# GpSimd's context split, the part that the high half leaves over, cut into twelve instructions of one key tile in place of four of three

## The chip, the cores and the metric

The kernel runs on one core of a Trainium2 chip. The metric is the device time of the whole program in microseconds. Five engines run side by side, each through its own list of instructions in order, and meet only through semaphores: TensorE (PE, matmuls and transposes; PEld is its weight load), VectorE (DVE), ScalarE (ACT), GpSimd (POOL) and SyncE (SP, which here only starts transfers).

## What is computed

One decoder block over 8 sequences of 56 tokens with 128 features, in float32:

```
x = layernorm(x + favor_attention(x))            # 16 heads of 8, 32 random features each, + bias
x = layernorm(x + cross_attention(x, ctx_768))   # 16 heads of 64; context (8, 1500, 96); + bias
x = layernorm(x + ffn(x))                        # silu(gate) * up, hidden 384, integer weights / 127

cross_attention:  q = x Wq;  k = ctx Wk;  v = ctx Wv      per head
                  out = softmax(q k^T / 8) v Wo + bo
```

Nearly all the work is in the cross attention. The kernel does not form `k` and `v`: it folds `Wk` into the queries and `Wv Wo` into one matrix for each head, so that each sequence has 896 queries (16 heads of 56) of 96 features against 1500 context rows of 96 features, and the weighted sum of the context rows is turned by the folded matrix at the end.

## The kernel before

**Split numbers.** The large products run in a reduced float32 format (`fp32r`). To keep the precision, each operand is held as a high half and what it leaves over: `ct_hi` and `ct_lo` (the context, features on partitions), `cn_hi` and `cn_lo` (the context, key rows on partitions), `q_hi` and `q_lo` (queries), `p_hi` and `p_lo` (exponentials). A product is three matmuls: high times high, low times high, high times low.

**Tiling.** The 1500 keys of a sequence are 12 key tiles of 125 (KT = 12, KP = 125). The 896 queries are two halves of 448. For each of the 12 tiles TensorE forms the scores (`sc`), ScalarE takes the exponential twice (`p_full`, L769, and `p_hi`, L774), VectorE subtracts them (`p_lo`, L1017), and two tiles later TensorE adds the tile into the sums (`acc`).

**The next sequence is prepared during this one.** In each sequence's loop of 12 tiles the table `ring_plan` places extra TensorE work in four places of each tile: 4 groups of transposes of the next context, 21 matmuls that find each query's largest score (`max`, L1327) and one transpose of the maxima. They use two PSUM buffers in turn (`mx`). VectorE reads each `max` buffer with a reduction (`max_part`, L1000) and so frees it. TensorE may begin the matmul of a slot when the slot two before has been freed. The matmuls stand under L1232, the line of the helper that issues them.

**What GpSimd does.** In the main loop, for each next sequence in this order: it forms `q_lo` (L554, four instructions of 224 columns on 96 partitions), scales the sums of the sequence before (`u_norm`, L573, four instructions of 224 elements on 96 partitions, behind a transfer), and then forms `cn_lo = ctx_nat - cn_hi` (`split_context`, L558 to L566) on 125 partitions: 12 tiles of 96 features. This last one waits for the context's landing and for ScalarE's `cn_hi` (L728, after tile 4), and its last instruction counts `nat_ready` up by one. TensorE waits for `nat_ready` before the first sums of a sequence, and the transfer queue before it overwrites `ctx_nat`. For every second sequence two `rstd` instructions (L580) of the output's layer norms follow.

**The set-up.** Before the loop the self attention and the first queries are computed, each engine by an order written out by hand (`PE_SETUP`, `ACT_SETUP`, `DVE_SETUP`, `POOL_SETUP`). There GpSimd calls `split_context(0, 0)` first, then `keys_eps(0)` (L527: adds a small constant to the key features `phi` of sequence pair 0), the first two of `ffn_values` (L543), `keys_eps(1)` and `keys_eps(2)`, `ffn_values(2)` and `keys_eps(3)`. TensorE's `key_values(j)`, the matmuls `sc<-v_masked,phi`, wait for `keys_eps(j)`.

After the set-up the loop is work(0), three rounds of two sequences, and work(7), so `split_context` runs eight times: once in the set-up and seven times beside a sequence.

Of the kernel before, what the change touches and what calls it, by code (L numbers as in the profile page):

```python
# [21 lines left out]
F32 = mybir.dt.float32  # L22
F32R = mybir.dt.float32r
I32 = mybir.dt.int32
ALU = mybir.AluOpType
# [13 lines left out]
C, NCTX = 96, 1500  # L39
KT, KP = 12, 125  # L40
# [41 lines left out]
def program(nc, x, ctx_in, sWq, sWk, sWv, sWo, sbo, proj, xWq, xWk, xWv, xWo, xbo, w_gate, w_up, w_down, out):  # L82
    with ExitStack() as stack:
        def sb(name, shape, dt=F32):
            return stack.enter_context(nc.sbuf_tensor(name, shape, dt))
# [37 lines left out]
        ctx_nat = sb("ctx_nat", [KP, 2, KT, C])  # L123
        cn_hi = [sb("cn_hi0", [KP, KT, C + 1], F32R)]
        cn_lo = [sb("cn_lo0", [KP, KT, C + 1], F32R)]
# [344 lines left out]
        def _(pool):  # L470
# [87 lines left out]
            def split_context(b, par):  # L558
                pool.wait_ge(ctx_landed[par], 16 * landing(b, par))
                pool.wait_ge(nathi_ready, b + 1)  # L560
                pool.sem_inc(pool_waited, 1)
                for n in range(4):
                    tiles = slice(KT // 4 * n, KT // 4 * (n + 1))
                    last = pool.tensor_tensor(cn_lo[par][:, tiles, 0:C], ctx_nat[:, par, tiles],  # L564
                                              cn_hi[par][:, tiles, 0:C].bitcast(F32), ALU.subtract)
                last.then_inc(nat_ready, 1)  # L566

            def normalize(b, par):
# [13 lines left out]
            def landing(b, par):  # L582

                if isinstance(b, int):
                    return b // 2 + 1
                return landing_of[0]
# [8 lines left out]
            bias_x()  # L595
            key_ones()
            split_context(0, 0)
            keys_eps(0)
            ffn_values(0)
# [17 lines left out]
            after(pool, "pool", "ones1")  # L617
            split_queries(1, 1)
            split_context(1, 1)

            with pool.Fori(0, 3) as k:
                landing_of[0] = k + 2
                split_queries(2 * k + 2, 0)
                normalize(2 * k, 0)
                split_context(2 * k + 2, 0)
                split_queries(2 * k + 3, 1)
                normalize(2 * k + 1, 1)
                split_context(2 * k + 3, 1)
                rstd(k, 0, "ve")
                rstd(k, 1, "ve3")  # L630
# [1092 lines left out]
```

## Time and profile before

| | |
|---|---|
| device time, median of 3 runs | 382.64 us (382.54 to 383.35) |
| the profiled execution | 382.97 us, of which the span of its instructions is 381.2 us |
| granted TensorE clock | 0.999 of full speed |
| busy: PE, PEld | 366.4 us (96%), 303.7 us (80%) |
| busy: DVE, ACT, POOL | 274.0 us (72%), 226.3 us (59%), 107.9 us (28%) |
| `cn_lo` split, L564 | 32 instructions, 29.8 us, mean 959 ns |

The busy time of an engine is the union of its instructions' spans. A row such as `x4` in a timeline is four instructions that follow one another, with the time from the first's start to the last's end. Two instructions on one engine overlap a little in the records, as the next starts before the last write of the one before is through. "Idle before" is time in which the engine had nothing running, and the name behind it is what ended it. The sequences of the loop take some 38 us each.

### The profile page before, as it was taken

Reading aid. Unit: us, or ns where it says so; the run is one execution under the profiler, and the core shown is the slowest. Engines: PE = TensorE matmul, PEld = TensorE weight load, DVE = VectorE, ACT = ScalarE, POOL = GpSimd, SP = SyncE. Lnnn points to the kernel's source line nnn. Section 1 sums busy time; section 2 is a strip of 40 time slices with the busy share of each in tenths; the row PEclk is TensorE's granted clock in tenths of the full one; section 3 lists DMA queues with packets and bytes.
Section 4 is the critical chain, followed back from the end, with each engine's and each line's share of the span. In section 5 each row is a group of like instructions: output and inputs, shape, how many; then the busy total and the mean of one; then the engine's idle time right before and its main releaser. Section 6 shows DMA issues by size and latency. Waiting matters only on the chain.

```text
span 381.2 us, 6652 instructions
## 1 busy us (share of the span) xinstructions
PE 366.4 (96%) x2069; PEld 303.7 (80%) x2069; DVE 274.0 (72%) x443; ACT 226.3 (59%) x324; POOL 107.9 (28%) x165
## 2 busy tenths in 40 slices
PE   7889998999999999999999999999999999999994
PEld 6669745788887888888878888888888888888883
DVE  1468784997699679687897697768986896644422
ACT  1386557665865676356765864466667763576710
POOL 7485502030306121404160306013523060003000
PEclk9999999999999999999999999999999999999999
DMA  7710001000011002000020011000200000001000
GB/s 189 195 61 3 3 0 55 7 0 2 1 42 57 3 0 69 31 2 0 5 92 0 0 40 58 0 0 0 97 0 0 10 27 0 0 11 46 0 2 7
DMA packets 8470, 10.63 MB, mean 28 GB/s; under 512 B 2820, under 2 KB 6460, under 8 KB 8452
## 3 DMA queue, kind: packets, MB, share of 16 engines
q1 hardware_dynamic: 7310, 9.30, 8.0%
q10 hardware_dynamic: 1142, 1.09, 1.1%
q8 instruction: 11, 0.18, 0.2%
q14 instruction: 7, 0.06, 0.0%
HBM read 10.08 MB, written 0.25 MB: 27 GB/s over the span
## 4 chain that ended last, share of the span: by engine, by line
PE 85%; issue 5%; DMA 4%; DVE 2%; ACT 1%; SPq 1%; POOL 0%; DVEq 0%; POOLq 0%
PE sc L1232 34%; PE acc L1232 32%; PE mx L1232 16%; DMA ctx_nat<-in_ctx_dram 3%; PE mx L1317 2%; DVE max_part L1000 1%; SPq L426 1%; DMA q_hi<-max_row 1%; ACT p_full L769 0%; DVE p_lo L1017 0%; PE sc L1465 0%; ACT cn_hi L728 0%; ACT ct_hi L721 0%; PE sc L1542 0%; ACT p_hi L774 0%
## 5 line engine op out<-in xcount | busy, mean ns | idle before, releaser
L769 ACT ACTIVATE p_full<-sc 125x896 f32<-125x896 f32 x95 | 87.4, 920 | 104.7 <-PE sc L1232 104.5
L1017 DVE TENSOR_TENSOR p_lo<-p_full,p_hi 125x896 fp32r<-125x896 f32 x95 | 109.8, 1156 | 18.8 <-ACT p_hi L774 17.6
L1000 DVE TENSOR_REDUCE max_part<-mx 128x1 f32<-128x500 f32 x147 | 96.0, 672 | 17.2 <-PE mx L1232 15.5
L774 ACT ACTIVATE p_hi<-sc 125x896 fp32r<-125x896 f32 x95 | 86.7, 912 | 0.0
L1232 PE MATMUL acc<-p_hi,cn_hi 125*97 125x448 f32 x192 | 72.6, 378 | 0.0
L1232 PE MATMUL sc<-q_hi,ct_hi 97*125 97x448 f32 x192 | 72.2, 376 | 0.2 <-DMA q_hi<-max_row 0.2
L1232 PE MATMUL sc<-q_hi,ct_lo 96*125 96x448 f32 x192 | 70.7, 368 | 0.0
L1232 PE MATMUL sc<-q_lo,ct_hi 96*125 96x448 f32 x192 | 70.2, 365 | 0.0
L1232 PE MATMUL acc<-p_lo,cn_hi 125*97 125x448 f32 x192 | 70.1, 365 | 0.0
L1232 PE MATMUL acc<-p_hi,cn_lo 125*97 125x448 f32 x192 | 70.1, 365 | 0.0
L1232 PE MATMUL mx<-ct_hi,q_hi 96*128 96x500 f32 x154 | 61.7, 401 | 2.6 <-DVE max_part L1000 2.0
L554 POOL TENSOR_TENSOR q_lo<-q_all,q_hi 96x224 fp32r<-96x224 f32 x32 | 29.8, 960 | 68.9 <-DVE q_hi L1075 67.1
L573 POOL TENSOR_TENSOR u_norm<-u,rsum_all 96x224 f32<-96x224 f32 x28 | 20.1, 746 | 90.4 <-DMA rsum_all<-rsum_dram 90.4
L1232 PEld LDWEIGHTS sc<-q_hi,ct_hi 97*125 97x125 f32 x192 | 35.6, 186 | 5.2 <-DMA q_hi<-max_row 0.5
L1232 PEld LDWEIGHTS sc<-q_hi,ct_lo 96*125 96x125 f32 x192 | 36.1, 188 | 4.3
L1232 PEld LDWEIGHTS sc<-q_lo,ct_hi 96*125 96x125 f32 x192 | 36.0, 188 | 3.4
L1232 PEld LDWEIGHTS acc<-p_hi,cn_lo 125*97 125x97 f32 x192 | 31.4, 164 | 8.8
L1232 PEld LDWEIGHTS mx<-ct_hi,q_hi 96*128 96x128 f32 x154 | 28.9, 188 | 10.6 <-DVE max_part L1000 4.4
L1232 PEld LDWEIGHTS acc<-p_lo,cn_hi 125*97 125x97 f32 x192 | 31.1, 162 | 7.8
L1232 PEld LDWEIGHTS acc<-p_hi,cn_hi 125*97 125x97 f32 x192 | 31.3, 163 | 4.7 <-issue 0.2
L564 POOL TENSOR_TENSOR cn_lo<-ctx_nat,cn_hi 125x288 fp32r<-125x288 f32 x32 | 29.8, 959 | 16.8 <-issue 13.1
L580 POOL TENSOR_TENSOR rstd<-ve,minus_half 128x1 f32<-128x1 f32 x8 | 4.4, 550 | 81.4 <-DVE ve L1033 81.4
(235 smaller groups left out, 383.4 us busy)
## 6 DMA issues: line engine op xcount, KB each, us to landing
ctx_nat<-in_ctx_dram SPq DMA_DIRECT2D x8, 562.5 KB
rsum_all<-rsum_dram SPq DMA_DIRECT2D x7, 336.0 KB, 2.9
wq_nat<-in_L_xattn_Wq_dram ACTq DMA_DIRECT2D x1, 512.0 KB, 5.8
wo_nat<-in_L_xattn_Wo_dram SPq DMA_DIRECT2D x1, 512.0 KB, 9.7
wk_nat<-in_L_xattn_Wk_dram ACTq DMA_DIRECT2D x1, 384.0 KB, 7.3
wv_nat<-in_L_xattn_Wv_dram SPq DMA_DIRECT2D x1, 384.0 KB, 8.7
x_sb<-in_x_dram SPq DMA_DIRECT2D x2, 112.0 KB
ffn_int<-in_L_ffn_w_gate_dram SPq DMA_DIRECT2D x1, 192.0 KB, 7.1
```

The lines of the kernel that those rows point to most:

```text
L426: sp.dma_start(dst[:], bias.rearrange("(a d) -> a d", a=1).broadcast_to([128, D])).then_inc(bias_landed, 16)
L554: last = pool.tensor_tensor(q_lo[par][:, cols], q_all[:, b, cols], q_hi[par][0:C, cols].bitcast(F32), ALU.subtract)
L564: last = pool.tensor_tensor(cn_lo[par][:, tiles, 0:C], ctx_nat[:, par, tiles], cn_hi[par][:, tiles, 0:C].bitcast(F32), ALU.subtract)
L573: last = pool.tensor_tensor(u_norm[:, heads, par, 0:S], u[0:C, :].rearrange("c (h i) -> c h i", h=H)[:, heads], rsum_all[:].rearrange("c ( ...
L580: pool.tensor_tensor(rstd2[:], ve2[:], minus_half[:, 0:1], ALU.pow).then_inc(rstd_ready, 1)
L769: act.activation(p_full[t % 2][:].rearrange("k (s q) -> k s q", s=2), sc[t % 2][0:KP, :, 0:QH], ACT.Exp)
L774: act.activation(p_hi[t % 3][:].rearrange("k (s q) -> k s q", s=2), sc[t % 2][0:KP, :, 0:QH], ACT.Exp).then_inc(phi_ready, 1)
L1000: dve.tensor_reduce(max_part[:, j, c:c + 1], mx[at % 2][:, 0:KC], AX.X, ALU.max).then_inc(mx_freed, 1)
L1017: dve.tensor_tensor(p_lo[t % 3][:], p_full[t % 2][:], p_hi[t % 3][:].bitcast(F32), ALU.subtract).then_inc(plo_ready, 1)
L1232: return pe.matmul(dst, lhsT, rhs, start=start, stop=stop, skip_group_check=True)
L1317: last = pe.transpose(mx[unit % 2][0:C, KP * n:KP * n + KP], ctx_nat[:, par, 3 * unit + n], ident[0:KP, 0:KP])
```

## The change

The loop over four groups of three key tiles in `split_context` becomes a loop over twelve tiles. The elements, the operation and the waits are the same; the last instruction still counts `nat_ready`.

```diff
-                for n in range(4):
-                    tiles = slice(KT // 4 * n, KT // 4 * (n + 1))
-                    last = pool.tensor_tensor(cn_lo[par][:, tiles, 0:C], ctx_nat[:, par, tiles],
-                                              cn_hi[par][:, tiles, 0:C].bitcast(F32), ALU.subtract)
+                for n in range(KT):
+                    last = pool.tensor_tensor(cn_lo[par][:, n, 0:C], ctx_nat[:, par, n],
+                                              cn_hi[par][:, n, 0:C].bitcast(F32), ALU.subtract)
                 last.then_inc(nat_ready, 1)
```

On GpSimd in the set-up, from the bias of `x` on, the list of instructions changes so (L564 is L563 after it, and 125x3x96 is three key tiles, 125x96 one):

```order
 L533 TENSOR_TENSOR x_sb<-x_sb,sbo_sb 128x512
 L522 MEMSET ct_hi 1x1500
-L564 TENSOR_TENSOR cn_lo<-ctx_nat,cn_hi 125x3x96 x4
+L563 TENSOR_TENSOR cn_lo<-ctx_nat,cn_hi 125x96 x12
 L527 TENSOR_SCALAR phi<-phi 128x512
 L543 TENSOR_SCALAR ffn_nat<-ffn_int 128x384 x2
```

Four instructions ahead of the first `keys_eps` (L527) have become twelve; the rest of the list stands as it stood.

On GpSimd in the loop, the first of a round's two sequences, from the scaling of the last sums to the next `q_lo` (ISA and REGISTER_ALU are the sequencer's own):

```order
-L569 ISA
-L573 TENSOR_TENSOR u_norm<-u,rsum_all 96x4x56 x4
+L568 ISA
+L572 TENSOR_TENSOR u_norm<-u,rsum_all 96x4x56 x4
 L559 ISA
-L564 TENSOR_TENSOR cn_lo<-ctx_nat,cn_hi 125x3x96 x4
+L563 TENSOR_TENSOR cn_lo<-ctx_nat,cn_hi 125x96 x12
 L546 REGISTER_ALU
 L554 ISA
```

The four of `cn_lo` behind `u_norm` have become twelve in the same place. No instruction moves on any other engine.

## Rows read from the trace of the kernel before

**Rows 1.** The page: busy time, and the chain of work that ended last.

```profile
PE 366.4 (96%) x2069; PEld 303.7 (80%) x2069; DVE 274.0 (72%) x443; ACT 226.3 (59%) x324; POOL 107.9 (28%) x165
PE 85%; issue 5%; DMA 4%; DVE 2%; ACT 1%; SPq 1%; POOL 0%; DVEq 0%; POOLq 0%
```

**Rows 2.** Two stretches: start:end, length, busy us (instructions) by engine, PE clock.

```profile
25.30:42.00 16.70, 16.62 (x201) 15.16 (x200) 13.89 (x46) 10.41 (x25) 9.51 (x10) 1.00 0.01 2
62.00:363.40 301.40, 298.63 (x1544) 252.79 (x1544) 230.17 (x339) 191.49 (x247) 77.20 (x90) 1.00 0.06 21
```

**Rows 3.** Waits: engine, line, releaser: us in total, times, longest.

```profile
PE mx L1232 <- DVE max_part L1000: 2.0, 5, 0.5
```

**Rows 4.** Timeline of DVE, the third sequence of the loop: start, us, instruction.

```profile
149.63 1.08 DVE L1017 TENSOR_TENSOR p_lo<-p_full,p_hi 125x896 fp32r<-125x896 f32 x1
152.74 2.12 DVE L1017 TENSOR_TENSOR p_lo<-p_full,p_hi 125x896 fp32r<-125x896 f32 x1
```

**Rows 5.** Timeline of POOL, the same place.

```profile
152.54 0.67 POOL L573 TENSOR_TENSOR u_norm<-u,rsum_all 96x224 f32<-96x224 f32 x1
153.18 0.73 POOL L564 TENSOR_TENSOR cn_lo<-ctx_nat,cn_hi 125x288 fp32r<-125x288 f32 x1
153.87 1.61 POOL L564 TENSOR_TENSOR cn_lo<-ctx_nat,cn_hi 125x288 fp32r<-125x288 f32 x1
```

**Rows 6.** Timeline of PE: the gap there, and the one of the second sequence.

```profile
155.50 0.50 PE L1232 MATMUL mx<-ct_hi,q_hi 96*128 96x500 f32 x1 [0.48 <-DVE max_part L1000]
119.18 0.49 PE L1232 MATMUL mx<-ct_hi,q_hi 96*128 96x500 f32 x1 [0.36 <-DVE max_part L1000]
```

**Rows 7.** The sixth sequence, where PE has no gap: DVE, POOL, PE.

```profile
273.53 1.52 DVE L1017 TENSOR_TENSOR p_lo<-p_full,p_hi 125x896 fp32r<-125x896 f32 x1
273.44 0.66 POOL L573 TENSOR_TENSOR u_norm<-u,rsum_all 96x224 f32<-96x224 f32 x1
275.70 0.50 PE L1232 MATMUL mx<-ct_hi,q_hi 96*128 96x500 f32 x1
```

**Rows 8.** Two-operand instructions of POOL: duration ns min/median/max.

```profile
L554 POOL TENSOR_TENSOR q_lo<-q_all,q_hi x32: 655/667/1953, 44.2 to 292.1; 96x224 fp32r<-96x224 f32 x32
L564 POOL TENSOR_TENSOR cn_lo<-ctx_nat,cn_hi x32: 720/762/1616, 20.4 to 312.6; 125x288 fp32r<-125x288 f32 x32
L533 POOL TENSOR_TENSOR x_sb<-x_sb,sbo_sb x1: 1267/1267/1267, 14.0 to 14.0; 128x512 f32<-128x512 f32 x1
```

**Rows 9.** Timeline of POOL: four copies of 8 elements; the set-up around the first split.

```profile
7.13 0.57 POOL L497 COPY proj_wide<-proj_sb 32x8 f32<-32x8 f32 x4
20.41 2.86 POOL L564 TENSOR_TENSOR cn_lo<-ctx_nat,cn_hi 125x288 fp32r<-125x288 f32 x4 [3.71 <-ACT cn_hi L728]
23.35 1.50 POOL L527 TENSOR_SCALAR phi<-phi 128x512 f32<-128x512 f32 x1
...
31.78 1.50 POOL L527 TENSOR_SCALAR phi<-phi 128x512 f32<-128x512 f32 x1
```

**Rows 10.** Timeline of PE in the set-up: the first and the last key_values.

```profile
25.32 1.11 PE L1232 MATMUL sc<-v_masked,phi 128*128 128x72 f32 x8
34.02 1.01 PE L1232 MATMUL sc<-v_masked,phi 128*128 128x72 f32 x8
```

**Rows 11.** The second p_lo beside a split: second sequence, then first, DVE and PE.

```profile
120.30 1.21 DVE L1017 TENSOR_TENSOR p_lo<-p_full,p_hi 125x896 fp32r<-125x896 f32 x1
121.44 0.67 DVE L1000 TENSOR_REDUCE max_part<-mx 128x1 f32<-128x500 f32 x1
123.63 0.39 PE L1232 MATMUL mx<-ct_hi,q_hi 96*128 96x500 f32 x1
82.15 2.06 DVE L1000 TENSOR_REDUCE max_part<-mx 128x1 f32<-128x500 f32 x3
83.11 0.39 PE L1232 MATMUL mx<-ct_hi,q_hi 96*128 96x500 f32 x1
```

**Rows 12.** Timeline of POOL, the first instruction behind a split in the loop.

```profile
161.66 0.55 POOL L580 TENSOR_TENSOR rstd<-ve,minus_half 128x1 f32<-128x1 f32 x1 [4.77 <-DVE ve L1033]
```

## The prediction

> **What bounds the kernel now.** The page comes first [rows 1]: TensorE (PE) is busy 96% of the span, the chain that ended last is 85% PE, and GpSimd (POOL) is busy 28% with 0% of that chain. GpSimd's time counts only where it holds up something that PE waits for. The stretches come next [rows 2]: PE is busy for 298.63 of 301.40 us in the loop and for 16.62 of 16.70 us in the set-up from 25.3 to 42.0 us, both at full clock. So the loop has 2.8 us to give, and most of it has one name in the list of waits: a `max` matmul waits for VectorE's reduction five times, 2.0 us in all, the longest 0.5 [rows 3].
>
> Why that reduction is late is in the timeline [rows 4 to 6]. A `p_lo` undisturbed takes 1.08 us. The one at 152.74 takes 2.12. GpSimd is then in the last of `u_norm` (until 153.21) and goes on into the first piece of `cn_lo` (153.18 to 153.91). `p_lo` ends at 154.86, 0.95 after that end; the second piece takes 1.61 us instead of some 0.75 and ends 0.62 after `p_lo`. Each stood still for the other: `p_lo` waited for two GpSimd instructions, 1.04 us, then GpSimd waited for it. Behind `p_lo` stand the reductions, and PE idles 0.48 us at 155.50. At 119.18 the same picture gives 0.36 us, and there are five such gaps. In the sixth sequence `p_lo` came 0.09 us behind the start of the last `u_norm`, waited for it alone (1.52 - 1.08 = 0.44 us), and PE had no gap [rows 7]. Gap and wait give PE's tolerance: 1.04 - 0.48 = 0.56 us. Beyond that it pays one for one.
>
> The Trainium skill ("SBUF — State Buffer", the section on SBUF's two sides) says the same as a rule: VectorE with two SBUF inputs and GpSimd take one shared port pair as an exclusive lock for the whole instruction. By that rule a shorter GpSimd instruction is a shorter wait, and the stalls above agree with it.
>
> **How long a piece of one tile takes.** No row shows a two-operand instruction of 96 elements. By the medians [rows 8], 288 elements take 0.762 us, 224 take 0.667 and 512 take 1.267.
> - From 288 and 512 a further element costs 0.505 / 224 = 2.25 ns, so 96 take 0.762 - 192 x 2.25 ns = 0.33 us. That is the low end.
> - From 224 and 288 it costs 0.095 / 64 = 1.48 ns, so 96 take 0.48 us. That is the high end.
> - A copy of 8 elements starts every 0.13 us [rows 9] (0.57 us for four, of which the last takes 0.18, the rest being three spacings), and with 96 x 2.25 = 0.22 us for the elements this gives 0.35, and a second operand adds something.
>
> I take the middle, 0.40 us a piece, with the next starting 0.04 earlier as now: 0.36 us apart (low 0.29, high 0.44).
>
> **The set-up: a cost.** The first split runs from 20.41 to 23.27 us [rows 9], with no `p_lo` beside it. Twelve pieces take 11 x 0.36 + 0.40 = 4.36 us and end at 24.77, 1.50 later. Behind it in GpSimd's list stand `keys_eps(0)` (23.35 to 24.85), `ffn_values`, and the other `keys_eps`, nearly without gaps to 33.28, so all of them are later by 1.50. PE's first `key_values` starts at 25.32 [rows 10] and could have started at 24.90, so it takes 1.50 - 0.42 = 1.08 us of that. The last `keys_eps` would end at 34.78, and PE's last `key_values`, at 34.02 now, would come at 35.10 by then, so that it and the ones between cost nothing more. As PE is full from there to 42 us [rows 2], nothing absorbs the 1.08. Low end: 11 x 0.29 + 0.33 = 3.52, later by 0.66, cost 0.24. High end: 11 x 0.44 + 0.48 = 5.3, later by 2.4, cost 2.0.
>
> **The loop: a gain.** Of seven splits beside a sequence, five have the gap. If `p_lo` still waits for the last `u_norm` and one piece, it is let in 0.73 - 0.40 = 0.33 us earlier. Four gaps of about 0.37 shrink to 0.04, and the one of 0.48 to 0.15. That is 5 x 0.33 = 1.65 us back for PE, which is the bound up to 363 us. Low piece: 0.40 earlier, and the gaps all but close, -1.88. High piece: 0.25 earlier, -1.25. A loss here needs a mechanism; it is the third rival.
>
> **What costs nothing.** A batch is now 1.5 us longer and meets a second `p_lo` in mid-run. That one now waits 1.21 - 1.08 = 0.13 us and could wait a whole piece, 0.40. In the second sequence the next matmul that needs a reduction behind it is at 123.63, and the reduction ends at 122.11 [rows 11]: 1.5 us of cover. In the first sequence the reductions behind the second `p_lo` begin at 82.15, the first ends about 0.67 later, and the matmul that needs it is at 83.11: 0.29 us of cover against 0.27 more of waiting. A third `p_lo`, some 3 us on, would meet at most the last piece. TensorE needs `nat_ready` only in the next sequence, and the transfer queue waits for it behind later events. The `rstd` instructions have 4.77 us of idle time ahead of them [rows 12].
>
> **Sum.** +1.08 - 1.65 = -0.57 us. The profiled execution took 382.97 us (span 381.2 and 1.8 around it), which gives 382.4. It lies 0.33 above the median of the runs, so for the median I say 382.64 - 0.57 = 382.1 us.
>
> **Rivals.**
> 1. Pieces are cheap (0.33 us): +0.24 - 1.88 = -1.64, so 381.0 us. For it: the copies' small fixed part [rows 9] and the longer of the two baselines. Against it: the slope between 224 and 288 elements is far flatter, and so a larger fixed part.
> 2. Pieces are dear (0.48 us): +2.0 - 1.25 = +0.75, so 383.4 us. For it: that same slope. Against it: 96 and 125 partitions may not compare, and the 512-element row then asks for more than the slope gives.
> 3. The other side, slower: the port isn't passed on between short pieces. The place is the edge from `u_norm` to `cn_lo`. There GpSimd's next instruction got ahead of a `p_lo` that had come 0.20 us into the one before [rows 4, 5]. `u_norm` uses 96 partitions and `cn_lo` 125, so the part of GpSimd that serves the last 29 is idle during `u_norm` and can begin `cn_lo` early. With short pieces it can be several ahead. If `p_lo` loses two rounds of 0.36 to them, the wait is what it was and the loop gives nothing: +1.08, so 383.7 us. From three rounds on each of the five gaps grows by 0.36, another 1.8 us. Against it: at 153.91 `p_lo`, already waiting, was let in ahead of the second piece, and its turn should come before the second short piece too.
>
> The Trainium skill ("GPSIMD Engine Reference", the section on instruction dispatch) speaks for this third rival: consecutive GpSimd instructions are no barrier between its cores, each starts the next as soon as its own share is done. By that rule alone the last cores could run well ahead; whether the port goes with them no row here shows.
>
> **How the numbers follow.** Chances: the forecast 0.42 (its own range 381.5 to 382.8), cheap pieces 0.20, dear pieces 0.14, the port not passed on 0.12. The remaining 0.12 is for what the set-up's order does when GpSimd shifts under VectorE, either way. The range of 8 in 10 takes in rival 1 with a little more, rival 2, and the edge of rival 3: 380.9 to 383.6. A measurement here tells about 0.2%, 0.77 us, from no change: faster is under 381.87, slower over 383.41. Faster is rival 1 and a third of the forecast, with a little of the rest: 0.37. Slower is rival 3 and half of rival 2, with a little of the rest: 0.20. Same: 0.43.
>
> **What would show it.** The spacing of `cn_lo` in the set-up, 0.36 us, and its last end near 24.8. The first `key_values` of PE near 26.4. The `p_lo` behind `u_norm` at about 1.7 us rather than 2.0 to 2.1. PE's waits for `max_part` at 0.3 us rather than 2.0. It is wrong if the spacing lies outside 0.29 to 0.44, if those `p_lo` still take 2 us, or if PE in the set-up doesn't move with GpSimd.

## The result, and the profile after

The changed kernel takes 380.09 us (median of 12 runs, 379.12 to 382.02); the kernel before took 383.20 us beside it (12 runs). The ratio of the two is 0.9918, with a 95% interval of 0.9897 to 0.9939: 0.8% faster, 3.1 us, where 0.57 us had been forecast. It lies below the low end of the stated range, 380.9. The profiled execution took 380.05 us, and its span went from 381.2 to 378.2 us.

The page of the changed kernel first: busy time by engine, and the chain of work that ended last.

```profile
PE 365.5 (97%) x2069; PEld 305.0 (81%) x2069; DVE 269.1 (71%) x443; ACT 226.2 (60%) x324; POOL 122.4 (32%) x229
PE 89%; DMA 4%; issue 2%; ACT 2%; SPq 1%; POOL 1%; DVE 1%; POOLq 0%; DVEq 0%; ACTq 0%
```

GpSimd is busy for 14.5 us more than in [rows 1], VectorE for 4.9 us less. In the chain "issue" went from 5% to 2% and PE from 85% to 89%. GpSimd's pieces, in the view of the tile `cn_lo` of the changed kernel (duration in ns, min/median/max):

```profile
L563 POOL TENSOR_TENSOR cn_lo<-ctx_nat,cn_hi x96: 341/382/1265, 20.2 to 312.6; 125x96 fp32r<-125x96 f32 x96
```

A piece takes 0.38 us, where 0.40 had been taken [rows 8]. The edge from `u_norm` to `cn_lo` in the third sequence, timelines of the changed kernel, DVE, POOL and PE (start, duration, instruction):

```profile
152.50 1.33 DVE L1016 TENSOR_TENSOR p_lo<-p_full,p_hi 125x896 fp32r<-125x896 f32 x1
152.21 0.67 POOL L572 TENSOR_TENSOR u_norm<-u,rsum_all 96x224 f32<-96x224 f32 x1
152.84 1.24 POOL L563 TENSOR_TENSOR cn_lo<-ctx_nat,cn_hi 125x96 fp32r<-125x96 f32 x1
154.42 0.37 PE L1231 MATMUL sc<-q_lo,ct_hi 96*125 96x448 f32 x1
154.62 0.39 PE L1231 MATMUL mx<-ct_hi,q_hi 96*128 96x500 f32 x1
154.85 0.37 PE L1231 MATMUL sc<-q_hi,ct_hi 97*125 97x448 f32 x1
```

`p_lo` comes 0.29 us into the last `u_norm` (0.20 us before [rows 4, 5]), and it takes 1.33 us instead of 2.12. The moment at which it comes is not what changed: in the five sequences with a gap it was 0.20 to 0.30 us into the last `u_norm`, and in the changed kernel it is 0.29 to 0.30 in all six. It ends at 153.83, 0.95 after the end of `u_norm` at 152.88: it waited for `u_norm` and for no piece of `cn_lo` at all. The first piece stood still for it (1.24 us). PE has no gap before the `max` matmul, and in the list of waits the two lines by which PE or its weight load waits for `max_part` [rows 3] have gone.

In the set-up, the changed kernel's timelines of POOL and PE:

```profile
20.21 4.05 POOL L563 TENSOR_TENSOR cn_lo<-ctx_nat,cn_hi 125x96 fp32r<-125x96 f32 x12 [2.63 <-ACT cn_hi L727]
24.34 1.50 POOL L527 TENSOR_SCALAR phi<-phi 128x512 f32<-128x512 f32 x1
25.89 0.33 PE L1231 MATMUL sc<-v_masked,phi 128*128 128x72 f32 x1 [0.70 <-POOL phi L527]
```

The batch is 4.05 us long rather than 2.86 [rows 9], and PE now waits 0.70 us for `keys_eps(0)`.

Where the time went is seen best by cutting the span at two instructions of PE, the first score matmul of the loop and the first matmul that spreads the last reciprocals. They are, for the kernel before and then for the changed one:

```profile
61.88 0.47 PE L1232 MATMUL sc<-q_hi,ct_hi 97*125 97x448 f32 x1 [0.23 <-DMA q_hi<-max_row]
363.56 0.34 PE L1232 MATMUL acc<-ident,last_recip 112*96 112x112 f32 x1
```

```profile
62.45 0.47 PE L1231 MATMUL sc<-q_hi,ct_hi 97*125 97x448 f32 x1 [0.23 <-DMA q_hi<-max_row]
360.56 0.34 PE L1231 MATMUL acc<-ident,last_recip 112*96 112x112 f32 x1
```

The loop went from 301.68 to 298.11 us, 3.57 less, and it begins 0.57 us later. This loop length is the steadiest measure here: the set-up before it moves by up to 2 us between profiles with the landing of the context (the first `cn_lo` starts between 19.7 and 21.7 us in the profiles of this document).

### The profile page after: what moved, and what is told of

It is laid out like the page before. It is cut to its first block, busy times and chain, and to the rows that moved or that the text cites. A ratio compares the mean times of both kernels' runs of the same rounds, so it can differ in the third digit from the quotient of the medians.

```text
span 378.2 us, 6716 instructions
## 1 busy us (share of the span) xinstructions
PE 365.5 (97%) x2069; PEld 305.0 (81%) x2069; DVE 269.1 (71%) x443; ACT 226.2 (60%) x324; POOL 122.4 (32%) x229
## 4 chain that ended last, share of the span: by engine, by line
PE 89%; DMA 4%; issue 2%; ACT 2%; SPq 1%; POOL 1%; DVE 1%; POOLq 0%; DVEq 0%; ACTq 0%
PE sc L1231 36%; PE acc L1231 33%; PE mx L1231 16%; DMA ctx_nat<-in_ctx_dram 3%; PE mx L1316 2%; SPq L426 1%; DMA q_hi<-max_row 1%; ACT p_full L768 0%; POOL phi L527 0%; ACT v_masked L645 0%; ACT cn_hi L727 0%; ACT ct_hi L720 0%; PE sc L1541 0%; ACT p_hi L773 0%; PE sc L1438 0%
## 5 line engine op out<-in xcount | busy, mean ns | idle before, releaser
L1016 DVE TENSOR_TENSOR p_lo<-p_full,p_hi 125x896 fp32r<-125x896 f32 x95 | 105.2, 1107 | 18.8 <-ACT p_hi L773 17.6
L1231 PE MATMUL mx<-ct_hi,q_hi 96*128 96x500 f32 x154 | 60.9, 396 | 0.7 <-ACT ct_hi L720 0.7
L563 POOL TENSOR_TENSOR cn_lo<-ctx_nat,cn_hi 125x96 fp32r<-125x96 f32 x96 | 44.4, 495 | 15.7 <-issue 13.1
```

Of the source, the lines that this page charges most:

```text
L563: last = pool.tensor_tensor(cn_lo[par][:, n, 0:C], ctx_nat[:, par, n], cn_hi[par][:, n, 0:C].bitcast(F32), ALU.subtract)
L1016: dve.tensor_tensor(p_lo[t % 3][:], p_full[t % 2][:], p_hi[t % 3][:].bitcast(F32), ALU.subtract).then_inc(plo_ready, 1)
L1231: return pe.matmul(dst, lhsT, rhs, start=start, stop=stop, skip_group_check=True)
```

## Why five small gaps were worth 3.3 us

The gaps that the kernel before shows add to 1.95 us, but the loop gave 3.57. The kernel before at the same edge, timeline of PE:

```profile
154.66 0.37 PE L1232 MATMUL sc<-q_lo,ct_hi 96*125 96x448 f32 x1
155.50 0.50 PE L1232 MATMUL mx<-ct_hi,q_hi 96*128 96x500 f32 x1 [0.48 <-DVE max_part L1000]
155.84 0.37 PE L1232 MATMUL sc<-q_hi,ct_hi 97*125 97x448 f32 x1
```

From start to start, the `max` matmul follows its predecessor by 0.84 us here and by 0.20 in the changed kernel (154.42 to 154.62), and the next one follows by 0.34 instead of 0.23. The edge costs 0.64 + 0.11 = 0.75 us, not the 0.48 of the record. The "idle before" is counted from the recorded end of the instruction before, and that record (0.37 us) reaches 0.16 us beyond the point at which the next matmul starts when nothing is in its way. Counted by starts, the four smaller gaps are worth 0.63 to 0.64 each, the five together 3.29 us. The first and the sixth sequence, which show no gap at all in the kernel before, give 0.17 and 0.12 more. That is 3.58, which is the loop's difference to 0.01 us.

The first sequence's 0.17 has another origin than the rest. The split beside it, `split_context(1, 1)`, has no `u_norm` ahead of it: GpSimd had been idle for 13.1 us. The `p_lo` that comes then waits for one piece in both kernels, so here the length of the piece counts (the kernel before, then the changed one):

```profile
77.72 1.51 DVE L1017 TENSOR_TENSOR p_lo<-p_full,p_hi 125x896 fp32r<-125x896 f32 x1
78.29 1.17 DVE L1016 TENSOR_TENSOR p_lo<-p_full,p_hi 125x896 fp32r<-125x896 f32 x1
```

## The experiments

Each kernel was timed beside the kernel before on the same chip. L numbers are those of each kernel. "Loop" is the length between the two PE instructions above in its profile; "`p_lo`" is the one beside or behind the last `u_norm` instructions, in the second to seventh sequence.

| kernel | ratio to before (95% interval) | loop, us | `p_lo`, us |
|---|---|---|---|
| before | | 301.7 | 2.0 to 2.1 in five, 1.5 in one |
| changed | 0.9918 (0.9897 to 0.9939) | 298.1 | 1.31 to 1.33 |
| twelve pieces in the set-up only | 1.0019 (0.9994 to 1.0044) | 301.6 | 2.0 in five, 1.5 in one |
| twelve pieces in the loop only | 0.9905 (0.9874 to 0.9937) | 298.1 | 1.32 to 1.33 |
| 1, 2, 3, 3, 3 tiles | 1.0097 (1.0067 to 1.0128) | 304.8 | 2.2 to 2.9 |
| four of three, with a wait | 0.9905 (0.9875 to 0.9934) | 298.3 | 1.32 to 1.41 |
| 96 partitions, then 29 | 0.9927 (0.9897 to 0.9956) | 298.4 | 1.32 to 1.33, 1.54 in one |
| six of two | 0.9913 (0.9886 to 0.9941) | 298.1 | 1.31 to 1.35 |
| 1, 1, 1, 3, 3, 3 tiles | 1.0322 (1.0251 to 1.0393) | 308.4 | 3.0 to 3.1 |
| 3, 3, 3, 2, 1 tiles | 1.0024 (0.9984 to 1.0065) | 302.2 | 2.0 to 2.1 in six |
| six of two, `u_norm` in eight | 0.9972 (0.9936 to 1.0008) | 302.0 | 1.9 to 2.3 |
| twelve of one, `u_norm` in eight | 0.9864 (0.9792 to 0.9937) | 298.1 | 1.12 to 1.18 |

**Set-up and loop apart.** The pieces' sizes depend on whether the split is the set-up's (`b` is the integer 0); first only the set-up in twelve:

```diff
+                at = 0
+                for count in ([1] * 12 if isinstance(b, int) and b == 0 else [3] * 4):
+                    tiles = slice(at, at + count)
+                    at += count
```

> Only the split in the set-up is cut into twelve pieces; the seven in the loop stay at four pieces of three tiles. Theory (two separate effects): the set-up costs PE what the first key_values starts later, 0.6 to 0.8 us, and the loop's five gaps of 0.36 to 0.48 us before a max matmul stay. The time is 0.6 to 0.8 us above the kernel before (ratio 1.001 to 1.003). Rival (the twelve pieces of the set-up shift the phase between GpSimd and VectorE for the whole loop, and that is where the gaps went): the gaps are gone here too, and the time is about 3 us below the kernel before.

```profile
26.36 0.33 PE L1234 MATMUL sc<-v_masked,phi 128*128 128x72 f32 x1 [0.64 <-POOL phi L527]
153.79 2.02 DVE L1019 TENSOR_TENSOR p_lo<-p_full,p_hi 125x896 fp32r<-125x896 f32 x1
```

(The timelines of PE and DVE.) The wait for `keys_eps(0)` is there, and so are the five gaps and the loop's old length. The ratio's interval holds the 1.001 to 1.003 expected, and 1 as well: the times alone don't show the cost, the PE rows do (`key_values` comes 0.72 us later than before, counted from the first `acc<-wo_nat,wvT` matmul). Then the opposite, `[3] * 4` in the set-up and `[1] * 12` in the loop:

> The set-up's split stays at four pieces of three tiles; the seven in the loop are twelve pieces of one. Theory: all of the gain and none of the cost: 3.5 to 4 us below the kernel before (ratio 0.990 to 0.991), 0.6 to 0.8 us below the changed kernel; first key_values of PE at its old place near 25.3 us, the five gaps gone. Rival (phase from the set-up): the gaps are back in part, the time is within 1 us of the kernel before.

The median is 379.35 us against 383.55, the loop 298.06 us, `key_values` at 25.52 us with no wait. The first theory held: the two parts are separate, and all of the gain is in the loop.

**Only the first piece short.** In the loop `[1, 2, 3, 3, 3]`:

> In the loop the split is cut into pieces of 1, 2, 3, 3 and 3 tiles, the set-up's stays at four of three. Theory (only the first piece behind u_norm matters, since GpSimd is inside it or has begun it when the p_lo comes): that p_lo takes 1.3 to 1.4 us as in the changed kernel, the five gaps are gone, and the time is 3 to 4 us below the kernel before, like the kernel with twelve pieces in the loop alone. Rival (every border between pieces counts, as VectorE is let in only if several come soon): most of the gain is missing, the time is less than 1.5 us below the kernel before.

Neither came about: 3.5 us slower than before. Timelines of DVE and POOL, third sequence:

```profile
155.20 2.22 DVE L1019 TENSOR_TENSOR p_lo<-p_full,p_hi 125x896 fp32r<-125x896 f32 x1
154.91 0.67 POOL L575 TENSOR_TENSOR u_norm<-u,rsum_all 96x224 f32<-96x224 f32 x1
155.54 3.22 POOL L566 TENSOR_TENSOR cn_lo<-ctx_nat,cn_hi 125x96 fp32r<-125x96 f32 x4
```

`p_lo` ends at 157.42. Counting back the 0.95 us that it took above from the end of its wait, it was let in at 156.47, behind two pieces, and in two sequences behind three. The first piece is the same short one as in the changed kernel, yet the port wasn't free before it. What comes later in GpSimd's list decides what happens here.

**A wait at the border.** Four pieces of three tiles, as before:

```diff
+                if not isinstance(b, int):
+                    pool.wait_ge(unorm_ready, b)
                 for n in range(4):
```

> The pieces stay four of three tiles, but in the loop GpSimd waits before the first one until the last u_norm has counted its semaphore, that is until all of GpSimd is through with it. Theory (the part of GpSimd that serves partitions 96 to 124 is idle in u_norm, begins the long first piece of cn_lo early, and so the port stays with GpSimd across the border): with the wait it can't begin early, the p_lo gets the port at the end of u_norm, takes 1.3 to 1.5 us in place of 2.0 to 2.1, and the time is 2.5 to 3.5 us below the kernel before. Rival (short pieces let VectorE in because the piece itself is short, wherever it begins): p_lo still waits for u_norm and a long piece, takes 2.0 us or more, and the time is that of the kernel before or up to 0.5 us above.

```profile
152.66 1.33 DVE L1019 TENSOR_TENSOR p_lo<-p_full,p_hi 125x896 fp32r<-125x896 f32 x1
152.37 0.67 POOL L575 TENSOR_TENSOR u_norm<-u,rsum_all 96x224 f32<-96x224 f32 x1
153.12 1.46 POOL L566 TENSOR_TENSOR cn_lo<-ctx_nat,cn_hi 125x288 fp32r<-125x288 f32 x1
```

The theory held. With the long pieces and one wait, `p_lo` is let in at the end of `u_norm`, and the loop is as short as with twelve pieces, to 0.2 us. That rest is the first sequence, where no `u_norm` stands ahead of the split and `p_lo` still takes 1.51 us. So behind `u_norm` the length of a piece is not what the gain needs.

**No work for the idle part.** The wait could also have helped by opening a moment between two instructions. So the pieces stay long and without a wait at the border, but leave the upper partitions for later:

```diff
+                for rows in ([slice(0, KP)] if isinstance(b, int) and b == 0 else [slice(0, 96), slice(96, KP)]):
+                    for n in range(4):
...
+                        last = pool.tensor_tensor(cn_lo[par][rows, tiles, 0:C], ctx_nat[rows, par, tiles],
+                                                  cn_hi[par][rows, tiles, 0:C].bitcast(F32), ALU.subtract)
                 last.then_inc(nat_ready, 1)
+                pool.wait_ge(nat_ready, b + 1)
```

> The seven splits of the loop are four pieces of three tiles on partitions 0 to 95 and then four of three tiles on partitions 96 to 124, with a wait for their own completion behind the last; the set-up's split is as before. So the piece behind u_norm is a long one, but has no work for the part of GpSimd that serves partitions 96 to 124 and is idle in u_norm. Theory (that idle part begins the next piece early and so keeps the port across the border): it has nothing to begin, the p_lo behind u_norm waits for u_norm alone, 1.3 to 1.4 us, no gap of PE before a max matmul there, time 2.5 to 4 us below the kernel before (other gaps may come, as the batch is twice as many instructions). Rival (GpSimd's own queue runs one instruction ahead across this border, whatever the partitions; only a wait at the border or a short piece mends that): p_lo takes 2.0 to 2.1 us, five gaps, time as before or above it.

```profile
154.93 1.33 DVE L1019 TENSOR_TENSOR p_lo<-p_full,p_hi 125x896 fp32r<-125x896 f32 x1
154.63 0.67 POOL L575 TENSOR_TENSOR u_norm<-u,rsum_all 96x224 f32<-96x224 f32 x1
155.26 1.58 POOL L565 TENSOR_TENSOR cn_lo<-ctx_nat,cn_hi 96x288 fp32r<-96x288 f32 x1
```

(The wait behind the last piece stands behind the set-up's split as well.) The theory held again. An instruction of 288 elements directly behind `u_norm` lets `p_lo` in first when it covers 96 partitions as `u_norm` does, and gets ahead of it when it covers 125 [rows 4, 5]. So what takes the port on is most likely the part of GpSimd that has nothing to do in `u_norm`. This agrees with the Trainium skill ("GPSIMD Engine Reference", the section on instruction dispatch): consecutive GpSimd instructions are no barrier between its cores.

**Sizes.** Pieces of two tiles, `[2] * 6` in the loop:

> In the loop six pieces of two tiles, the set-up as before. Theory (a piece holds the port until its end, and the p_lo loses one round at the border): a piece takes about 0.53 us, p_lo 1.08 + 0.24 + 0.5 = 1.8 us, PE's stall before the max matmul shrinks from 0.53 to about 0.3 us, the time is 1 to 1.5 us below the kernel before. Rival (with two or more tiles in a piece GpSimd keeps the port for several pieces, as with pieces of 1, 2, 3, 3, 3 tiles, where p_lo lost two or three rounds): p_lo takes 2.2 us or more, the time is 1 us or more above the kernel before. Second rival (a piece shorter than u_norm's is enough): p_lo takes 1.3 to 1.4 us and the time is 3.5 to 4 us below.

```profile
152.03 1.35 DVE L1019 TENSOR_TENSOR p_lo<-p_full,p_hi 125x896 fp32r<-125x896 f32 x1
152.40 1.41 POOL L566 TENSOR_TENSOR cn_lo<-ctx_nat,cn_hi 125x192 fp32r<-125x192 f32 x1
```

`p_lo` takes 1.31 to 1.35 us and the loop is 298.1: my theory (a round lost at the border) and the first rival fell, the second rival held. Then `[1, 1, 1, 3, 3, 3]`:

> In the loop pieces of 1, 1, 1, 3, 3 and 3 tiles, the set-up as before. Theory (the idle part of GpSimd runs ahead through the pieces during u_norm, and what it is in at the end of u_norm decides; with 1, 2, 3, 3, 3 that was the piece of two): behind three short pieces it is still in a short one, p_lo takes 1.3 to 1.4 us behind u_norm, and the time is 3 to 4 us below the kernel before. Rival (any long piece soon behind the border spoils it, since the idle part gets into it): p_lo takes 2 us or more, the time is that of the kernel before or above it.

```profile
154.51 3.14 DVE L1019 TENSOR_TENSOR p_lo<-p_full,p_hi 125x896 fp32r<-125x896 f32 x1
154.32 0.67 POOL L575 TENSOR_TENSOR u_norm<-u,rsum_all 96x224 f32<-96x224 f32 x1
154.95 0.39 POOL L566 TENSOR_TENSOR cn_lo<-ctx_nat,cn_hi 125x96 fp32r<-125x96 f32 x1
155.92 0.77 POOL L566 TENSOR_TENSOR cn_lo<-ctx_nat,cn_hi 125x288 fp32r<-125x288 f32 x1
158.29 0.50 PE L1234 MATMUL mx<-ct_hi,q_hi 96*128 96x500 f32 x1 [1.50 <-DVE max_part L1002]
```

(Timelines of DVE, POOL and PE; two more short pieces lie between the two `cn_lo` rows.) The rival held: `p_lo` waits through `u_norm`, three short pieces and the first long one, in all six sequences, and PE stands still for 1.37 to 1.50 us. Its first three pieces are those of the changed kernel. The four timed runs took 390.3 to 397.7 us. The profile is of the shortest, and its loop is 6.7 us longer than before; why the others took longer still was not looked into. And `[3, 3, 3, 2, 1]`:

> In the loop pieces of 3, 3, 3, 2 and 1 tiles, the set-up as before: the first piece is the long one again. Theory (the border behind u_norm decides, not the number of pieces): p_lo takes 2.0 to 2.1 us there, the five gaps are as before, time within 0.8 us of the kernel before. Rival (more and shorter pieces anywhere in the batch help): the time is 1 us or more below.

```profile
152.27 2.04 DVE L1019 TENSOR_TENSOR p_lo<-p_full,p_hi 125x896 fp32r<-125x896 f32 x1
```

The theory held, with a gap in all six sequences: more or shorter pieces as such are worth nothing.

**What fits all of these.** This account is inferred from the kernels above; no record shows the parts of GpSimd one by one. The idle part takes the pieces of `cn_lo` while the rest of GpSimd is still in `u_norm`, about one for each `u_norm` instruction, which come every 0.63 us. With pieces shorter than that (0.33 or 0.52 us from start to start) it has always finished and waits when a `u_norm` instruction ends, and the port is free for VectorE. With pieces of 0.72 it falls behind and is still in one when `u_norm` ends. Then the rest joins in with the first piece and the port isn't given back until, at the end of some piece, the idle part happens to have nothing left or to be between two pieces. With four of three it runs out of pieces first, and one is lost. With long pieces behind short ones it is in the long ones while the rest does the short ones, and two to four are lost.

This says that `u_norm`'s instructions matter as much as the pieces. So `u_norm` was cut into eight (112 elements, 0.38 us apart), with pieces of two and then of one:

```diff
-                for n in range(4):
-                    heads = slice(H // 4 * n, H // 4 * (n + 1))
+                for n in range(8):
+                    heads = slice(H // 8 * n, H // 8 * (n + 1))
```

> u_norm is cut into eight instructions of two heads (112 elements) in place of four, and the loop's split is six pieces of two tiles; the set-up as before. Theory (the part of GpSimd that is idle in u_norm takes one piece of cn_lo with each u_norm instruction; if a piece is longer than a u_norm instruction it falls behind and still holds the port when u_norm ends): a u_norm instruction now comes every 0.37 us or so and a piece of two takes 0.5, so it is behind, and the p_lo that comes beside the last u_norm instructions loses the border and the first piece: it takes 2.0 to 2.4 us, PE stalls before the max matmul in most sequences, time within 1 us of the kernel before or above it. Rival (what counts is the piece alone, and a piece of two is short enough, as it was with four u_norm instructions): p_lo takes 1.1 to 1.4 us and the time is 3 to 4 us below the kernel before.

```profile
152.31 2.34 DVE L1019 TENSOR_TENSOR p_lo<-p_full,p_hi 125x896 fp32r<-125x896 f32 x1
152.10 1.59 POOL L575 TENSOR_TENSOR u_norm<-u,rsum_all 96x112 f32<-96x112 f32 x4
153.65 1.42 POOL L566 TENSOR_TENSOR cn_lo<-ctx_nat,cn_hi 125x192 fp32r<-125x192 f32 x1
```

> As the last one, with u_norm in eight instructions, but the loop's split in twelve pieces of one tile. Theory (as there): a piece of one, 0.33 us, is no longer than a u_norm instruction, the idle part keeps up, the port is free at the ends of u_norm: p_lo takes 1.1 to 1.4 us and the time is 3 to 4 us below the kernel before. Rival (eight u_norm instructions spoil it by themselves, whatever the pieces): p_lo takes 1.8 us or more, and the time is like that of the kernel with pieces of two.

```profile
151.45 1.18 DVE L1019 TENSOR_TENSOR p_lo<-p_full,p_hi 125x896 fp32r<-125x896 f32 x1
151.25 2.05 POOL L575 TENSOR_TENSOR u_norm<-u,rsum_all 96x112 f32<-96x112 f32 x3
```

The pieces of two that were short enough beside `u_norm` in four lose again beside `u_norm` in eight: in this sequence `p_lo` passes three ends of `u_norm` instructions before it gets the port, and PE has six gaps. With pieces of one it gets the port at the first end. That is the theory's main point. It also speaks against a simpler rival, that only the step from a 96-partition to a 125-partition instruction keeps the port: the ends passed here lie between two `u_norm` instructions of 96 partitions each, before the recorded start of any `cn_lo`, and the two kernels differ only in the size of the later pieces. One detail failed: with pieces of two, `p_lo` came in at the end of `u_norm` and not one piece later.

**The changed kernel and the best version on one chip.** The version has the set-up's split as before, the loop's in twelve, and `u_norm` in eight; it is the kernel of the table's last row.

> The changed kernel once more, beside the next one on one chip. All theories: 3 to 3.5 us below the kernel before, ratio 0.991 to 0.992, span about 378.2 us.

> The version that the experiments point to: the set-up's split as before in four pieces of three tiles, the loop's in twelve of one, u_norm in eight instructions. Theory (the set-up's twelve pieces cost PE 0.6 to 0.8 us and the loop has no gap of this kind left in either): 0.6 to 0.9 us below the changed kernel on the same chip, span about 377.4 us. Rival (the difference of spans between runs is scatter): within 0.3 us of the changed kernel.

Medians 380.21 and 379.82 us, ratios to the kernel before 0.9915 (0.9881 to 0.9948) and 0.9910 (0.9881 to 0.9939). The difference of 0.39 us is within the scatter, so it isn't shown that this version beats the changed kernel. Its 0.9864 in the table came from four runs, and these nine are the better measure. In these profiles both loops are 298.1 us long, and the changed kernel has its wait of 0.65 us for `keys_eps(0)` while the other has none. But the other's span is 379.8 against 377.6: its context landed later, and the granted clock was 0.81 from 10 to 20 us and 0.69 from 20 to 25 us, shares of full speed, where the changed kernel had 1.00. The 0.7 us in the set-up are less than this part of the kernel moves by itself.

## Why the prediction was wrong, step by step

- **What bounds the kernel, and where.** Right. PE is the bound, and the loss is the `max` matmul behind the `p_lo` that meets the end of `u_norm`. But the cap on it was wrong: the loop was said to have 2.8 us to give, by PE's recorded busy time, and it gave 3.57.
- **How much earlier `p_lo` gets in, 0.33 us.** This step failed, and in the mechanism. `p_lo` was thought still to wait for `u_norm` and one piece, a short one in place of a long one. It waits for no piece, and is let in about 0.7 us earlier behind `u_norm`.
- **PE's idle time, 2.0 us [rows 3, 6].** The second step that failed, a term that was mis-sized. The five gaps were taken at their recorded idle time. By the starts of the matmuls they were worth 3.29 us, and two sequences with no recorded gap gave 0.29 more. The tolerance was mis-sized with it: 0.56 us in the prediction, 0.40 by the starts (a wait of 0.93 us puts 0.74 between two starts that otherwise lie 0.20 apart). With 0.40 it holds for the longer waits: 1.14 us gives 0.94 between the starts, 1.93 gives 1.74, with the sizes 1, 2, 3, 3, 3 and 1, 1, 1, 3, 3, 3.
- **The two together, -1.65 us.** Neither error explains the miss alone. With the gaps at their true size and `p_lo` 0.33 us earlier, the loop still gives 5 x 0.33 = 1.65 us. With 0.7 us and the recorded gaps it gives 1.95. With both it gives 3.29, and the two sequences without a gap make it 3.58.
- **The set-up, +1.08 us.** The right mechanism, and the central size was a little high. The pieces come 0.33 us apart and not 0.36, the batch is 4.05 - 2.86 = 1.19 us longer, and less the 0.42 of cover this is 0.77. `key_values` comes 0.77 later than before, counted from the first `acc<-wo_nat,wvT` matmul (20.57 us before, 20.37 after). The high end by the slope between 224 and 288 elements was not borne out, nor was the fear that 96 and 125 partitions may not compare: 288 elements come every 0.73 us on 96 partitions and every 0.72 on 125 or 29.
- **What costs nothing.** Held. No new gap of PE at the second or third `p_lo`, none at `rstd`, none at the transfers.
- **The sum.** -3.57 + 0.77 is -2.8 us, and the context had landed 0.2 us earlier: the span's -3.0 us. The forecast was -0.57, and the range ended 0.8 us above the result.
- **The third rival.** Its mechanism, the idle part of GpSimd running ahead, is what the experiments point to, as the cause of the lost border in the kernel before. Its sign for this change was wrong: with evenly short pieces `p_lo` lost no border in any sequence. The kernel that it feared is the one with 1, 1, 1, 3, 3, 3 tiles, whose loop is 6.7 us longer.

What stays open: when exactly a waiting `p_lo` is let in once the idle part has fallen behind (two or three pieces with 1, 2, 3, 3, 3; the end of `u_norm` with pieces of two and eight `u_norm` instructions), and why one of six sequences has no gap in the kernel before. There, and in the one such sequence of the kernel with twelve pieces in the set-up only, `p_lo` came 0.09 and 0.12 us into the last `u_norm`, and in the ten with a gap 0.20 to 0.30 us; why so small a shift decides isn't shown. The records show one start for a GpSimd instruction and not each of its parts, so the running ahead is inferred from the kernels above, not seen.

## What to carry to other kernels

Where PE waits on another engine, take the loss from the starts of its matmuls and not from the recorded idle time, which here hid 0.16 us and more of each stall; sequences with no recorded gap can hide some too. Where GpSimd and VectorE share work on SBUF, look at the borders between GpSimd instructions of different partition counts: let the instructions on more partitions be evenly short against the others, or put one wait at the border. One such wait gave 3.4 of the 3.6 us with the old pieces, at no cost that could be seen. Work that is cheap in a loop may sit on the path in the set-up, so cut only the copy that profits (0.77 us by the rows of PE here, which the times of whole kernels do not separate).

## What the runs showed of the hardware

- A two-operand GpSimd instruction comes every 0.33 us with 96 elements, 0.38 with 112, 0.52 with 192, 0.63 with 224 and 0.72 with 288. With 288 it is 0.72 to 0.73 on 29, 96 or 125 partitions alike.
- VectorE's two-input `p_lo` of 896 elements, 1.08 us alone, was held back by up to 2.06 us, past four ends of GpSimd instructions in a row to the fifth, with the sizes 1, 1, 1, 3, 3, 3. The rule of the Trainium skill ("SBUF — State Buffer", the section on SBUF's two sides) is that the first to start holds the shared pair for the whole instruction. The trace agrees for one instruction, and shows that the hold can go on across several of GpSimd's.
- VectorE's reductions from PSUM (`max_part`), one input, were never longer than 0.68 us beside the same GpSimd work.
